# Float32 statistics in the first layer of a two-layer graph network, and its softmax carried as a running average

## The chip, the cores and the metric

The kernel runs on one core of a Trainium2 chip. The metric is the device time of one execution in microseconds (us). The times given are the median of a few executions; one more execution was recorded by the profiler, and all rows below are from that one.

## The reference

There are 100,000 nodes with 128 float32 features each and 25,000 edges, sorted by their target node. Two layers follow each other:

```python
gathered = x[src]                               # layer 0
scores = einsum('ed,d->e', gathered, W0[0])
w = exp(scores - seg_max[dst])
out = segment_sum((w / denom[dst])[:, None] * gathered, dst)
x = layernorm(x + out)
bf = ssp(ssp(basis(edge_weight) @ W1 + b1) @ W2 + b2)   # layer 1
msg = x[src] * edge_attr * bf * cut(edge_weight)
node_h = segment_prod(msg, dst)
x = layernorm(x + ssp(node_h @ W3 + b3))
```

Most nodes have no edge. For these the answer is a layernorm of x, a constant row c added (ssp of a product of ones with W3), and a second layernorm. That is called the dense path below; it covers all 100,000 rows. Rows with edges are computed apart and overwrite their place in the output at the end.

## The kernel before

Edges are laid out in 196 tiles of 128, taken four at a time: 49 quads. The dense path takes 1024 rows at a time, one "octet" of eight 128-row tiles: 98 octets. Every engine has its own program, written out by hand; engines meet only at semaphores, and each engine works strictly in the order in which its program is written.

- **Stage F** (steps i = 0 to 48): octet i of the dense path, and beside it the scores of quad i and the search for where x[src] rows will later be found (`find` on TensorE, `compare_sources` and `use_found` on VectorE).
- **The turn**: a softmax over all edges, run on VectorE, TensorE and ScalarE with rows of 256 edges on 98 partitions. It ends with `bw` (the exponentials) and `rden` (one over the running sum), and with `decay_flat`, the factor by which a running sum is multiplied at each edge (1 or less inside a node, 0 at a node's first edge).
- **Stage S** (steps i = 49 to 99): octet i of the dense path, and beside it the weighted sums of quad i - 49. ScalarE scales the gathered rows by `bw` (`weigh`), TensorE turns them so that edges lie along the free dimension (bank `psX`), VectorE runs a scan over 512 edges (`running_sum`), TensorE turns the result back (`psR`), and VectorE forms U = sum times `rden` plus x[dst] (`node_sums`), which SyncE stores to `node_rows`. GpSimd gathers x[dst] into `xd`.
- **Stage B**: layer 1, 49 quads, and the scatter of the finished rows. The diff doesn't touch it.

The dense path of one octet, in the order of its dependences: the load of x (512 KB) into `xo`; `bn_stats` for eight tiles and small operations that give the variance V (`dense_stats`, `stats_part`); ScalarE's `first_rstd`, which gives one over the deviation and the deviation itself (a row of `stats`); TensorE's `fill`, which copies x into two banks of `D` (four tiles to a bank) by an identity matmul of 512 columns and adds c by a bf16 matmul; ScalarE's `square_sums`; the statistics are turned by TensorE (`transpose_stats`), copied by ScalarE (`copy_stats`), and multiplied by `rhs_sel` into the same two banks (`add_terms`, deviation times c minus the mean); VectorE forms the second variance and scale; ScalarE writes the result with that scale (`dense_out`, first half b=0, then b=1), and SyncE stores it.

In the program before, the statistics go through TensorE in bf16. VectorE splits each of the 32 float32 columns into three bf16 parts by five small operations (`split_stats`: cast, subtract, cast, subtract, cast), so that one bf16 matmul turns them and two bf16 matmuls of 512 columns add the terms.

Two rules of order matter. ScalarE's step i is: `dense_out(i-2, 0)`, `first_rstd(i)`, `dense_out(i-2, 1)`, `second_rstd(i-1)`, `square_sums(i)`, `copy_stats(i)`; in stage S `weigh` comes first. TensorE's step i is `fill(i)` (each half waits for that half of `dense_out(i-2)`), `add_terms(i-1)`, then in stage S the turning of `bx`, then `transpose_stats(i)`, then `find` in stage F or the turning back in stage S. The load of an octet waits for the octet two earlier:

```python
def load_dense(i, slot, half):
    wait_past(sp, bn_done, i - 1)
    wait_past(sp, d_filled[1], i - 1)
```

## Time and profile before

| | us |
|---|---|
| median of 3 executions | 1270.79 (1269.43 to 1277.31) |
| the profiled execution | 1271.13, of which 1269.3 are the span from first to last instruction |
| setup | from 0 to about 35 |
| stage F | from about 35 to 340 |
| the turn | from about 340 to 357 |
| stage S | from 357 to about 700 |
| stage B | from about 704 to 1269 |

Over the whole span VectorE is busy 90%, ScalarE 84%, GpSimd 63%, TensorE's matmuls 57%. These are averages over stages with different limits, so the stages have to be read apart. A matmul record's duration includes its way through the array, so two records that stand in a row overlap; the distance between their starts is what one costs in a stream. The same holds, less strongly, on the other engines. A float32 matmul stands in the trace as two records (x2 for one matmul), a float32 transpose as one.

### The profile page before, as it was taken

How to read it: one execution, taken by the hardware profiler on the slowest of the kernel's cores; microseconds unless marked ns; L12 is line 12 of the kernel's file. 1: busy time of each engine (PE TensorE's matmuls, PEld its weight loads, DVE VectorE, ACT ScalarE, POOL GpSimd, SP SyncE). 2: the span in 40 equal slices, each digit the busy share in tenths (PEclk: the TensorE clock that was granted, in tenths of full speed). 3: DMA queues.
4: the chain of work that ended last, by engine and by line, in shares of the span. 5: the costliest groups of instructions: out<-in, count | busy, mean ns of one | idle time of the engine just before them, and what ended most of it. 6: DMA issues, size and time to landing. Idle time of an engine off the chain costs nothing.

```text
span 1269.3 us, 23562 instructions
## 1 busy us (share of the span) xinstructions
PE 727.8 (57%) x2885; PEld 368.6 (29%) x2915; DVE 1143.2 (90%) x5751; ACT 1069.2 (84%) x4173; POOL 803.8 (63%) x788
## 2 busy tenths in 40 slices
PE   0766677666456666666666255655555555555551
PEld 0333333333222332322322032322333232232330
DVE  6999999999868888888887399999999999999993
ACT  1788888899569999999999378888888889988883
POOL 6777677760005555555555667777777777777634
PEclk9999999999869999999999567667676766768675
DMA  4688888887338878878787433343444444444420
GB/s 136 197 258 257 257 254 258 257 265 221 126 134 266 277 261 273 263 275 273 263 275 240 142 100 112 116 116 119 123 124 124 127 127 125 127 127 128 127 80 30
DMA packets 162495, 233.59 MB, mean 184 GB/s; under 512 B 22551, under 2 KB 102942, under 8 KB 162422
## 3 DMA queue, kind: packets, MB, share of 16 engines
q1 hardware_dynamic: 137334, 194.15, 47.2%
q0 software_dynamic: 25088, 38.81, 11.7%
q14 instruction: 69, 0.57, 0.1%
q8 instruction: 4, 0.07, 0.0%
HBM read 168.40 MB, written 77.09 MB: 193 GB/s over the span
## 4 chain that ended last, share of the span: by engine, by line
POOL 27%; ACT 21%; issue 19%; DVE 17%; DMA 7%; PE 6%; ACTq 1%; SPq 1%; DVEq 0%; POOLq 0%
POOL out_dram L474 15%; POOL gathered L435 12%; ACT work L1061 9%; DMA work<-in_x 6%; ACT ajunk L1038 6%; DVE work L507 4%; PE bank L1205 4%; ACT work L1092 2%; DVE junk L707 2%; DVE junk L695 2%; DVE work L685 1%; ACT work L1045 1%; PE bank L1206 1%; ACT work L1029 1%; ACT work L1028 1%
## 5 line engine op out<-in xcount | busy, mean ns | idle before, releaser
L435 POOL DMA_INDIRECT work<-in_x,xd_idx x196 | 195.5, 997 | 231.3 <-DVE work L802 184.4
L1205 PE MATMUL bank<-work,ident 128*128 128x512 f32 x392 | 235.2, 684 | 172.7 <-ACT work L1061 159.0
L435 POOL DMA_INDIRECT gathered<-node_rows,row_idx x196 | 213.0, 1087 | 68.2 <-issue 68.2
L474 POOL DMA_INDIRECT out_dram<-work,out_idx x196 | 194.2, 991 | 90.0 <-issue 57.3
L435 POOL DMA_INDIRECT gathered<-in_x,src_i x196 | 200.9, 1025 | 67.5 <-issue 60.9
L1038 ACT ACTIVATE ajunk<-bank 128x128 f32<-128x128 f32 x784 | 204.8, 290 | 29.4 <-ACT work L1029 15.5
L1061 ACT ACTIVATE work<-bank,work 128x128 f32<-128x128 f32 x784 | 223.9, 380 | 1.1 <-DVE work L653 0.4
L1303 PE MATMUL bank<-work,w2s 128*128 128x512 f32 x98 | 100.3, 1127 | 215.0 <-DVE work L956 215.0
L507 DVE BATCH_NORM_STATS2 work<-work 128x6 f32<-128x128 f32 x784 | 169.5, 278 | 12.0 <-DMA work<-in_x 10.9
L1038 ACT ACTIVATION_READ_ACCUMULATOR ajunk<-bank 128x1 f32 x784 | 173.4, 221 | 0.0
L1205 PEld LDWEIGHTS bank<-work,ident 128*128 128x128 f32 x392 | 63.7, 201 | 254.9 <-ACT work L1061 162.6
L1121 ACT ACTIVATE work<-work,ones 128x512 f32<-128x512 f32 x147 | 105.8, 720 | 1.7
L1307 PE MATMUL bank<-work,w1s 128*128 128x512 f32 x98 | 92.2, 1045 | 18.2 <-ACT work L1170 18.2
L1119 ACT ACTIVATE work<-work 128x512 f32<-128x512 f32 x147 | 91.6, 623 | 1.7
L1303 PEld LDWEIGHTS bank<-work,w2s 128*128 128x128 f32 x98 | 24.1, 305 | 227.9 <-DVE work L956 128.4
L1314 PEld LDWEIGHTS bank<-w3s,work 128*128 128x128 f32 x392 | 74.3, 264 | 35.2 <-issue 31.7
L1177 ACT ACTIVATE work<-work 128x128 f32<-128x128 f32 x196 | 80.1, 479 | 2.2 <-DVE work L991 2.2
L1092 ACT ACTIVATE work<-gathered,bw 128x128 f32 (+1 forms) x196 | 63.7, 422 | 9.0 <-DVEq L782 8.8
L1314 PE MATMUL bank<-w3s,work 128*128 128x128 f32 x392 | 69.9, 338 | 0.5 <-issue 0.4
L802 DVE SCALAR_TENSOR_TENSOR work<-bank,rden,work 128x128 f32<-128x128 f32 x196 | 67.4, 346 | 1.8 <-PE bank L1288 0.8
L1206 PE MATMUL bank<-c,ones_bf 128*128 128x512 bf16 x169 | 67.6, 400 | 0.0
L945 DVE BATCH_NORM_STATS2 work<-gathered 128x6 f32<-128x128 f32 x196 | 54.0, 276 | 13.6 <-DMA gathered<-node_rows,row_idx 13.6
(208 smaller groups left out, 2085.8 us busy)
## 6 DMA issues: line engine op xcount, KB each, us to landing
work<-in_x SPq DMA_DIRECT2D x98, 512.0 KB
out_dram<-work SPq DMA_DIRECT2D x97, 512.0 KB
work<-in_src_flat SPq DMA_DIRECT2D x49, 256.0 KB, 5.4
work<-decay_flat SPq DMA_DIRECT2D x49, 256.0 KB
node_rows<-work SPq DMA_DIRECT2D x49, 256.0 KB
work<-in_weight_flat SPq DMA_DIRECT2D x49, 256.0 KB, 4.0
work<-cont_flat SPq DMA_DIRECT2D x49, 256.0 KB, 3.9
work<-in_attr SPq DMA_DIRECT2D x48, 256.0 KB, 2.9
```

Source lines behind the costliest of these rows:

```text
L435: nc.gpsimd.indirect_dma_start(dst, None, table, bass.IndirectOffsetOnAxis(ap=idx[:, t:t + 1], axis=0), bounds_check=bound, oob_is_err=Fal ...
L474: nc.gpsimd.indirect_dma_start(out, bass.IndirectOffsetOnAxis(ap=out_idx[:, t:t + 1], axis=0), o[s][:, j, :], None, bounds_check=last_node ...
L507: ins = v.bn_stats(st[s][:, j, :], xo[s][:, j, :])
L1038: qs_c.add(a(ajunk[:, j % 2, :], D[s][j // QUAD][:, (j % QUAD) * P:(j % QUAD + 1) * P], ACT.Square, accum_out=qsum[s][:, j:j + 1]))
L1061: ins = a(oo[s][:, j, :], D[s][b][:, (j % QUAD) * P:(j % QUAD + 1) * P], ACT.Copy, scale=scale[s][:, j:j + 1])
L1092: ins = a(bx[s][:, j, :], G[:, t, :], ACT.Copy, scale=bw[:, t])
L1119: chain.add(a(l, l, ACT.Exp, scale=-1.0))
L1121: chain.add(a(l, l, ACT.Ln, bias=one))
L1205: mm(D[s][b][:, :], ident[:, :], xo[s][:, QUAD * b:QUAD * (b + 1), :], start=True, stop=False)
L1303: mm(Z2[qs][:, :], w2[:, :], h1, start=True, stop=True).then_inc(z2_done, 1)
L1307: mm(Z1[s][:, :], w1[:, :], e0, start=True, stop=True).then_inc(z1_done, 1)
L1314: ins = mm(Z3[qs][:, j * P:(j + 1) * P], prod[qs][:, j * P:(j + 1) * P], w3[:, :], start=False, stop=(j == QUAD - 1))
```

## The change

It has four parts.

1. `stats` is now 17 float32 columns (8 deviations, 8 of twice the mean, one of ones). `split_stats` is gone. TensorE turns the 17 columns as float32, ScalarE copies 17 rows, and `add_terms` is two float32 matmuls of 17 rows by 512 columns against a float32 `rhs_sel`. Its constants are built by other setup operations of VectorE.
2. The turn divides on the edge side. It computes bw = weight over running sum, and decay = (sum before this edge) over (sum with it), so that the scan carries an average instead of a sum; `rden` is gone. `decay_flat` can be stored only when this division is done, at the end of the turn, where it was stored right after ScalarE's exponential before.
3. `weigh` moves from ScalarE (four activations of 128 columns) to VectorE (one product of 512 columns). ScalarE no longer waits for the end of the turn.
4. x[dst] is added by TensorE: an identity matmul of `xd` opens the bank `psR`, and the four transposes of the scan's result become four accumulating float32 matmuls. `node_sums` on VectorE is now one copy of 512 columns. The gather of `xd` waits for `r_T` instead of `u_ready`.

The core of the diff:

```diff
-    TERMS = 3 * 4 * OCT
+    TERMS = 2 * OCT + 1
-        rhs_sel = sb("rhs_sel", [P, OCT, F], BF16)
+        rhs_sel = sb("rhs_sel", [TERMS, OCT, F])
             def gather_nodes(q):
-                wait_past(pool, u_ready, q - 1)
+                wait_past(pool, r_T, q - 1)
-                twice_mean = stats[s][:, 3, :]
+                twice_mean = stats[s][:, OCT:2 * OCT]
+                wait_past(dve, stat_T, i - 1)
-                split_stats(i, s, lambda n: use_found(k, n + 1) if n < QUAD - 1 and live(k, NO) else None)
+                if live(k, NO):
+                    for j in range(1, QUAD):
+                        use_found(k, j)
-            soft.link(v.tensor_scalar(den_c[:, :], den_c[:, :], 1e-20, None, ALU.max))
-            soft.link(v.reciprocal(den_c[:, :], den_c[:, :]))
-            assert soft.n == 20
+            soft.add(v.tensor_scalar(da_c[:, :], den_c[:, :], 1e-20, None, ALU.max))
+            soft.link(v.tensor_tensor(den_c[:, :], den_c[:, :], bw_c[:, :], ALU.subtract))
+            soft.link(v.reciprocal(da_c[:, :], da_c[:, :]))
+            soft.add(v.tensor_tensor(bw_c[:, :], bw_c[:, :], da_c[:, :], ALU.mult))
+            soft.link(v.tensor_tensor(decay_c[:, :], den_c[:, :], da_c[:, :], ALU.mult))
+            v.sem_inc(decay_ready, 1)
+            assert soft.n == 23
-            def node_sums(q, s, h, j):
-                ins = v.scalar_tensor_tensor(U[s][:, j, :], psR[:, j * P:(j + 1) * P],
-                                             rden[:, bass.ds(QUAD * q + j, 1)], xd[s][:, j, :],
-                                             ALU.mult, ALU.add)
+            def weigh(q, s):
+
+                wait_past(dve, bx_T, q - 1)
+                v.tensor_tensor(bx[s], G[:, QUAD * q:QUAD * q + QUAD, :],
+                                bw[:, QUAD * q:QUAD * q + QUAD].unsqueeze(2).to_broadcast([P, QUAD, F]),
+                                ALU.mult).then_inc(bx_ready, 1)
+
+            def node_sums(q, s, h):
+
+                dve.wait_ge(r_T, q + 1)
+                wait_past(dve, u_stored[s], 16 * h)
+                v.tensor_copy(U[s].rearrange("p a b -> p (a b)"), psR[:, :]).then_inc(u_ready, 1)
-            def weigh(q, s):
-                wait_past(act, bx_T, q - 1)
-                for j in range(QUAD):
-                    t = bass.ds(QUAD * q + j, 1)
-                    ins = a(bx[s][:, j, :], G[:, t, :], ACT.Copy, scale=bw[:, t])
-                ins.then_inc(bx_ready, 1)
             def transpose_stats(i, s):
-                pe.wait_ge(c_split, SPLIT_OPS * (i + 1))
+                pe.wait_ge(c_r, 3 * i + 3)
+                pe.wait_ge(c_var, VAR_OPS * (i + 1))
                 wait_past(pe, stat_copied, i)
-                mm(psT[:, 0:P], parts[s], ident_bf[:, :], start=True, stop=True).then_inc(stat_T, 1)
+                nc.tensor.transpose(psT[0:TERMS, 0:P], stats[s][:, 0:TERMS], ident[:, :]).then_inc(stat_T, 1)
                     pe.wait_ge(scan_done, q + 1)
+                    pe.wait_ge(xd_in[qs], 64 * (qh + 1))
                     wait_past(pe, u_ready, q)
+                    mm(psR[:, :], ident[:, :], xd[qs], start=True, stop=False)
                     for j in range(QUAD):
-                        ins = nc.tensor.transpose(psR[:, j * P:(j + 1) * P], RT[qs][:, j * P:(j + 1) * P],
-                                                  ident[:, :])
+                        ins = mm(psR[:, j * P:(j + 1) * P], RT[qs][:, j * P:(j + 1) * P], ident[:, :],
+                                 start=False, stop=(j == QUAD - 1))
                     ins.then_inc(r_T, 1)
```

On TensorE one step in the middle of stage S stands so before (L1205 and L1206 are `fill`, L1218 `add_terms`, L1279 the turning of `bx`, L1211 the statistics, L1288 the turning back):

```order
L1205 MATMUL bank<-work,ident 128x512
L1206 MATMUL bank<-c,ones_bf 128x512
L1205 MATMUL bank<-work,ident 128x512
L1206 MATMUL bank<-c,ones_bf 128x512
L1216 ISA
L1218 MATMUL bank<-rhs_sel,work 128x512 x2
L1276 REGISTER_ALU
L1279 MATMUL bank<-ident,work 128x128 x4
L1209 ISA
L1211 MATMUL bank<-ident_bf,work 128x128
L1288 MATMUL bank<-ident,work 128x128 x4
```

And the same step now (L1161 and L1162 are `fill`, L1175 `add_terms`, L1234 the turning of `bx`, L1168 the statistics, L1243 the new matmul of `xd`, L1245 the turning back):

```order
L1161 MATMUL bank<-work,ident 128x512
L1162 MATMUL bank<-c,ones_bf 128x512
L1161 MATMUL bank<-work,ident 128x512
L1162 MATMUL bank<-c,ones_bf 128x512
L1173 ISA
L1175 MATMUL bank<-rhs_sel,work 128x512 x2
L1231 REGISTER_ALU
L1234 MATMUL bank<-ident,work 128x128 x4
L1165 ISA
L1166 ISA
L1168 MATMUL bank<-ident,work 17x128
L1243 MATMUL bank<-work,ident 128x512
L1245 MATMUL bank<-ident,work 128x128 x4
```

The order of the steps is the same; one matmul of 512 columns is new, and the two of `add_terms` are float32.

On VectorE a step of stage S stands so before, from the first product of `node_sums` (L802) to the last of the split operations (L665 to L677):

```order
L802 SCALAR_TENSOR_TENSOR work<-bank,rden,work 128x128
L646 SCALAR_TENSOR_TENSOR work<-work,cneg 128x8
L802 SCALAR_TENSOR_TENSOR work<-bank,rden,work 128x128
L649 TENSOR_TENSOR work<-work 128x8
L665 CAST work<-work 128x32
L802 SCALAR_TENSOR_TENSOR work<-bank,rden,work 128x128
L668 TENSOR_TENSOR work<-work 128x32
L802 SCALAR_TENSOR_TENSOR work<-bank,rden,work 128x128
L671 CAST work<-work 128x32
L507 BN_STATS work<-work 128x6 x2
L674 TENSOR_TENSOR work<-work 128x32
L507 BN_STATS work<-work 128x6 x2
```

And the same place now (L770 is `weigh`, L778 the copy of `node_sums`, L501 `bn_stats`, L643 the second scale):

```order
L770 TENSOR_TENSOR work<-gathered,bw 128x512
L636 SCALAR_TENSOR_TENSOR work<-work,cneg 128x8
L778 COPY work<-bank 128x512
L639 TENSOR_TENSOR work<-work 128x8
L501 BN_STATS work<-work 128x6 x4
L643 TENSOR_TENSOR work<-work 128x8
L501 BN_STATS work<-work 128x6 x4
```

The copy now stands ahead of L639, whose result `second_rstd` on ScalarE waits for, and the whole copy waits for the turning back on TensorE.

## Rows read from the trace of the kernel before

**Rows 1.** Two stretches: length, busy PE, PEld, DVE, ACT, POOL, clock, DMA share, GB/s
```profile
50.00:289.00 239.00, 167.12 (x949) 80.23 (x966) 234.58 (x1722) 213.31 (x1152) 173.90 (x170) 0.96 0.84 258
400.00:674.00 274.00, 173.99 (x685) 80.94 (x682) 231.58 (x1204) 261.59 (x1370) 160.42 (x162) 0.98 0.80 269
```

**Rows 2.** `copy_stats`, once per octet: count, duration, first and last start in four stretches
```profile
L1053 ACT ACTIVATE work<-bank x39: 293/328/331, 50.8 to 288.3; 128x128 bf16<-128x128 f32 x39
...
L1053 ACT ACTIVATE work<-bank x8: 328/328/330, 288.3 to 330.2; 128x128 bf16<-128x128 f32 x8
...
L1053 ACT ACTIVATE work<-bank x41: 286/327/330, 400.7 to 673.4; 128x128 bf16<-128x128 f32 x41
...
L1053 ACT ACTIVATE work<-bank x11: 286/328/330, 455.6 to 523.1; 128x128 bf16<-128x128 f32 x11
```

**Rows 3.** Stage S, ScalarE in order of time: start, us, engine, line
```profile
482.65 0.29 ACT L1053 ACTIVATE work<-bank 128x128 bf16<-128x128 f32 x1
482.86 1.28 ACT L1092 ACTIVATE work<-gathered,bw 128x128 f32 x4
484.04 1.11 ACT L1061 ACTIVATE work<-bank,work 128x128 f32<-128x128 f32 x4
```

**Rows 4.** Stage S, TensorE in order of time, the same step
```profile
486.78 1.13 PE L1205 MATMUL bank<-work,ident 128*128 128x512 f32 x2 [0.17 <-ACT work L1061]
...
487.96 0.59 PE L1218 MATMUL bank<-rhs_sel,work 128*128 128x512 bf16 x2
488.39 0.60 PE L1279 MATMUL bank<-ident,work 128*128 128x128 f32 x4
488.82 0.22 PE L1211 MATMUL bank<-ident_bf,work 128*128 128x128 bf16 x1
```

**Rows 5.** TensorE: a float32 matmul that didn't wait, and one at half clock
```profile
41.86 1.02 PE L1205 MATMUL bank<-work,ident 128*128 128x512 f32 x2
42.72 0.38 PE L1206 MATMUL bank<-c,ones_bf 128*128 128x512 bf16 x1
...
443.84 2.04 PE L1205 MATMUL bank<-work,ident 128*128 128x512 f32 x2 [0.83 <-ACT work L1061]
```

**Rows 6.** Stage F, all engines in order of time: from one load to the next
```profile
174.97 0.49 SPq L308 DMA_DIRECT2D work<-in_x  x1
...
181.33 1.64 DVE L507 BATCH_NORM_STATS2 work<-work 128x6 f32<-128x128 f32 x8 [0.47 <-DMA work<-in_x]
...
184.10 0.30 ACT L1045 ACTIVATE work<-work,epst 128x8 f32<-128x8 f32 x1 [0.65 <-DVE work L526]
...
185.84 1.13 PE L1205 MATMUL bank<-work,ident 128*128 128x512 f32 x2 [1.21 <-ACT work L1061]
187.41 0.33 SPq L308 DMA_DIRECT2D work<-in_x  x1
```

**Rows 7.** From the turned statistics on TensorE to their copy on ScalarE
```profile
365.11 0.22 PE L1211 MATMUL bank<-ident_bf,work 128*128 128x128 bf16 x1
...
365.37 0.28 ACT L1053 ACTIVATE work<-bank 128x128 bf16<-128x128 f32 x1 [0.29 <-PE bank L1211]
```

**Rows 8.** Stage B: eight records of four float32 matmuls, and a product on VectorE
```profile
907.55 0.68 DVE L915 TENSOR_TENSOR work<-work 128x512 f32<-128x512 f32 x1
...
917.46 1.20 PE L1314 MATMUL bank<-w3s,work 128*128 128x128 f32 x8
```

**Rows 9.** Stage S, all engines: one load of x, and the work that waits for it
```profile
488.44 0.35 SPq L308 DMA_DIRECT2D work<-in_x  x1
...
493.62 0.49 DVE L507 BATCH_NORM_STATS2 work<-work 128x6 f32<-128x128 f32 x2 [0.24 <-DMA work<-in_x]
...
495.82 1.27 DVE L794 TENSOR_TENSOR_SCAN work<-work,bank 128x512 f32<-128x512 f32 x1
```

**Rows 10.** The turn, in order of time: the first load of stage S, and ScalarE
```profile
349.90 0.37 SPq L308 DMA_DIRECT2D work<-in_x  x1
...
356.85 1.28 ACT L1092 ACTIVATE work<-gathered,bw 128x128 f32<-128x128 f32 x4 [8.80 <-DVEq L782]
```

More of the change, by code:

```diff
@@ L492, in _ @@
             ch.add(v.memset(zero_c[:, :], 0.0))
-            for padded in (dhigh, drest, dfirst, parts[0], parts[1]):
+            for padded in (dhigh, drest, dfirst):
                 ch.add(v.memset(padded, 0.0))
@@ L611, in _ @@
             ch.settle()
-            ch.link(v.tensor_scalar(blk[:, :], blk[:, :], last3[:, :], None, ALU.add))
+            for j in range(OCT):
+                ch.add(v.scalar_tensor_tensor(rhs_sel[:, j, :], ones[0:TERMS, :], halves[:, j:j + 1], rhs_sel[:, j, :],
+                                              ALU.mult, ALU.add))
+            ch.settle()
             for k in range(3):
-                part, left = rhs_sel[:, k, :], crow if k == 0 else ctmp
-                ch.link(v.tensor_copy(part, left[:, :]))
-                ch.add(v.scalar_tensor_tensor(ctmp2[:, :], part, ident[:, k:k + 1], ctmp2[:, :],
+                part, left = b3part, crow if k == 0 else ctmp
+                ch.link(v.tensor_copy(part[:, :], left[:, :]))
+                ch.add(v.scalar_tensor_tensor(ctmp2[:, :], part[:, :], ident[:, k:k + 1], ctmp2[:, :],
@@ L654, in second_scale @@
                 var2.end()
-            def split_stats(i, s, between):
-                dve.wait_ge(c_r, 3 * i + 3)
-                dve.wait_ge(c_var, VAR_OPS * (i + 1))
-                wait_past(dve, stat_T, i - 1)
-                split.begin(i)
-                n = 4 * OCT
-                a0, a1, a2 = (parts[s][:, k * n:(k + 1) * n] for k in range(3))
-                whole = stats[s].rearrange("p a b -> p (a b)")
-                split.add(v.tensor_copy(a0, whole))
-                between(0)
-                split.settle()
-                split.add(v.tensor_tensor(rest1[s], whole, a0, ALU.subtract))
-                between(1)
-                split.settle()
-                split.add(v.tensor_copy(a1, rest1[s]))
-                between(2)
-                split.settle()
-                split.add(v.tensor_tensor(rest2[s], rest1[s], a1, ALU.subtract))
-                between(3)
-                split.settle()
-                split.add(v.tensor_copy(a2, rest2[s]))
-                split.end()
             def compare_sources(q, s, h):
@@ L811, in step_a2 @@
                 qn, sn, hn_ = back(i, s, h, NQ + 2)
+                qw, sw, hw = back(i, s, h, NQ)
                 def sums(n):
-                    if live(qn, NQ):
-                        node_sums(qn, sn, hn_, n)
+                    if n == 0 and live(qw, NQ):
+                        weigh(qw, sw)
+                    if n == 1 and live(qn, NQ):
+                        node_sums(qn, sn, hn_)
                 def more(n):
@@ L831, in step_a2 @@
                     sums(1)
-                if live(i, NO):
-                    split_stats(i, s, more)
-                else:
-                    more(0)
-                    more(1)
+                for n in range(4):
+                    more(n)
                 if live(k, NO):
@@ L1217, in add_terms @@
                 for b in range(2):
[L1218 removed]
+                    ins = mm(D[s][b][:, :], statsT[s], rhs_sel[0:TERMS, QUAD * b:QUAD * (b + 1), :], start=False, stop=True,
                              skip_group_check=True)
@@ L1261, in _ @@
             mm(E2[0:H, 0:1], carry_row[0:1, 0:H], e1_, start=True, stop=True).then_inc(soft_pe, 1)
-            pe.wait_ge(soft_dve, 20)
-            for bank, src in ((E0, bw_c), (E1, den_c)):
-                for g in range(2):
-                    nc.tensor.transpose(bank[:, g * H:(g + 1) * H], src[:, g * P:(g + 1) * P], eh
-                                        ).then_inc(soft_pe, 1)
+            pe.wait_ge(soft_dve, 23)
+            for g in range(2):
+                nc.tensor.transpose(E0[:, g * H:(g + 1) * H], bw_c[:, g * P:(g + 1) * P], eh).then_inc(soft_pe, 1)
             def step_a2(i, s, h):
```

61 lines of the change are left out of this document (16 added, 45 removed).

## The prediction

> **What bounds the kernel now.** I read the stages apart first. Busy shares by stretch [rows 1]: in stage F VectorE is busy 98% (234.6 of 239 us), in stage S ScalarE 95% (261.6 of 274). Stage B isn't touched and counts as unchanged. Next the pace, from one instruction that runs once per octet [rows 2]: stage F takes 6.25 us an octet while the gathers run (237.5 us for 38), 5.99 in its last seven steps, and stage S 6.82 (272.7 us for 40), of which 6.75 where nothing disturbs it (67.5 us for 10).
>
> A busy share of 98% seems to say that stage F is bound by VectorE. The rows in order of time say that there is a second bound beside it. Start at the load of an octet [rows 6]: 6.36 us later bn_stats, which had waited for it, begins; 2.77 later ScalarE's first_rstd, which had waited for the variance; 1.74 later the second half of fill, which had waited for ScalarE's output; 1.57 later the load of the octet after next. This circle is 12.44 us and serves two octets: 6.22 an octet. Nothing in it is changed by the edit. VectorE's work and this **load loop** run at the same pace.
>
> In stage S the bound is plainly ScalarE. Its weigh costs 1.18 us of each step (482.86 to 484.04 [rows 3]), and it alone falls from ScalarE's list.
>
> **What the change puts on TensorE.** A float32 matmul of 512 columns costs 0.86 us in a stream (41.86 to 42.72 [rows 5]), and more where it starts after a wait: the second half of fill takes 1.18 up to add_terms (486.78 to 487.96 [rows 4]), of which its bf16 matmul has 0.22, so 0.96. The two bf16 matmuls of add_terms cost 0.43 together (487.96 to 488.39 [rows 4]). Now they are float32: 1.72. The new matmul of xd costs 0.96. The four transposes cost 0.43 (488.39 to 488.82); the four float32 matmuls in their place are eight records, 1.20 us in all with about 0.27 for the last one's way through [rows 8], so about 0.13 apart: 1.0. TensorE's own step in stage S becomes: fill 1.08 (0.86 and 0.22) and 1.18 (the second half waits), add_terms 1.72, bx 0.43, statistics 0.11, xd 0.96, back 1.0, together **6.5 us**. Before it was 3.7 (fill as now, 0.43, 0.43, 0.11, 0.43) and never the bound.
>
> That 17 rows of float32 cost as much as 128 no row shows. The bounds are 0.43 us (the bf16 pair) and 1.92 (two that start after a wait). I take 1.72, since the row nearest to it is the one that streams the same 512 float32 columns.
>
> **The statistics loop.** Longer matmuls make a circle that had slack. From the turned statistics: to ScalarE's copy 0.26 us (365.11 to 365.37 [rows 7]), 0.31 with a float32 record that is 0.05 longer; from the copy to the second half of fill 4.13 us before, of which weigh's 1.18 goes: 2.95 [rows 3, 4]; fill to add_terms 1.18 (486.78 to 487.96); add_terms 1.72; bx 0.43; and the next statistics are turned. Sum **6.59 us** in stage S; in stage F, without bx, **6.16**. With add_terms at 0.43 it was 4.9 and hidden.
>
> **The load loop in stage S** also grows, since TensorE's back-turning now stands in it: load to bn_stats 5.18 us, bn_stats to the end of the scan 3.47 (493.62 to 497.09 [rows 9]), less about 0.4 of split operations and their waits; 0.06; xd and back 1.96; first half of fill 1.07; second half to the next load 1.66 (486.78 to 488.44 [rows 4, 9]). That is 13.0 us for two octets, **6.5**.
>
> **VectorE.** It loses five small operations per step (their order in the program is in the text ahead; together at most 1 us) and in stage S four products of 128 columns, and gains weigh, 0.68 us by a product of the same shape [rows 8], and a copy of 512 columns from PSUM, between 0.6 (the same, started in a stream) and 1.0. No PSUM copy of this size stands in the rows. The Trainium skill (VectorE: DVE Perf Modes, The TRN2 errata) gives a PSUM read of float32 120 cycles and one per element at 0.96 GHz; as an estimate that is 0.66 us, and no run shows it yet. Stage S today has 5.76 us of VectorE's busy time a step (231.6 of 274 us at 6.82 [rows 1]); minus up to 1 and minus four products of about 0.28, plus 0.68 and at most 1.0, that is 5.3 to 5.8, under the circles above. ScalarE falls to 6.75 - 1.18 = 5.6. So VectorE's gain of stage F and ScalarE's of stage S both meet the next bound almost at once.
>
> **The sum**, against the profiled execution's 1271.13 us (span 1269.3 and 1.8 around it; it is 0.3 above the median):
> - Stage F with gathers: the load loop at 6.22 stays, the statistics loop is 6.16. 38 steps of 6.25 become 6.22: -1.
> - Its last eight steps, 5.99 by VectorE alone: the statistics loop at 6.16 takes over: +1.4.
> - The turn. ScalarE no longer idles 8.8 us until bw is ready and then weighs for 1.2 [rows 10], so TensorE's first fill, which waits for ScalarE's output behind that, starts some 2 us earlier. But the first load of stage S (349.90 [rows 10]) stands on SyncE behind the store of decay, which now waits for the division: that ends near 356, when bw is nearly ready, and with some 2 us for the store the load moves 8 us, to about 358. By 5.18 us its octet lands at 363. I take -1, between -3 and +3.
> - Stage S: three circles at 6.5, 6.5 and 6.59. Circles so close disturb each other, so I take 6.65 instead of 6.82 for 48 steps: -8.
> - The last quad of stage S: xd and back are 1.3 us longer, the copy 0.4 shorter: +1.
> - The setup exchanges small operations of VectorE for about as many: 0.
> Together -8: about **1263 us**. I put the forecast at 1262.
>
> **The clock.** The granted clock is 0.96 in stage F and 0.98 in stage S [rows 1]: at two levels, 2.4 and 1.2 GHz, that is about 19 and 11 us at the half. A float32 fill then takes 2.04 instead of 1.13 us [rows 4, 5], and stage S loses 2.7 us in 40 steps by it (6.82 against 6.75). My sum holds full clock, since TensorE's idle gaps nearly vanish in stage S. The Trainium skill (TensorE: Matmul & The Clock Gate, Part 4: PE-mode transpose) says that transposes don't raise the clock as matmuls do; the change turns four transposes a step into matmuls, which by that rule also speaks for full clock, and no row here shows it.
>
> **Rivals.**
> 1. The clock dips as often as before. Then nearly all the time at half is on the path and half of it is lost: (19 + 11)/2 = 15 us. 1277. For it: stage F, with TensorE busier (70% against 64%), has the lower clock. Against it: the gaps get shorter. 15%.
> 2. Slower: the load becomes the bound of stage S. Its place is SyncE's wait for fill of the octet two earlier, and fill moves behind xd and back. It decides once the load takes over 5.5 us; at stage F's 6.36 [rows 6] the circle is 14.2, 7.1 an octet, 48 times 0.3 over today's 6.82: +14, in all about 1286. For it: the traffic per step is higher than in stage F (269 against 258 GB/s). Against it: at that traffic it lands in 5.18 today. 13%.
> 3. Faster: 17 rows cost near the lower bound, 0.43. Both statistics loops vanish; the load loops stay at 6.22 and 6.5. Stage S 6.5, the last steps of stage F 5.6 (5.99 less some 0.4): 1263 - 7 - 4 = 1252. For it: fewer rows. Against it: the columns that are streamed are the same. 12%.
> 4. Neither loop binds where I see them and stage F falls to VectorE's 5.6, stage S to 6.3: 1215. Against it: the load loop was measured step by step. 5%.
>
> **How the numbers follow.** My forecast has 45%, with its own range 1255 to 1270; the rivals have 15, 13, 12 and 5; the remaining 10% are waits that I don't see, of either sign. A measurement of this kernel can tell about 1% from no change, 12.7 us, which is 1258 and 1283 here. Faster by over 1%: rivals 3 and 4, a quarter of the forecast's own spread and some of the rest, 0.33. Slower by over 1%: rival 2 and some of the rest, 0.17. Within 1%: 0.50. The range takes in the clock and load rivals and most of the faster one: 1247 to 1288.
>
> **What the changed profile would show.** In stage F: the copy of the statistics paces at 6.15 to 6.25, VectorE falls from 98 to about 90% busy, and it waits for the load of x or for ScalarE's second_rstd. In stage S: ScalarE idles about 1 us a step before its copy of the statistics, waiting for TensorE; TensorE is the busiest engine; add_terms' two matmuls start 0.86 apart; the pace is 6.5 to 6.75; the clock is 1.00. The first load of stage S starts near 358. Stage B keeps its length. I am wrong if the two matmuls start at another distance, if the load of x takes over 5.5 us in stage S, or if the clock stays below 1.

## The result and the profile after

| | before | after |
|---|---|---|
| median, 4 executions each on the same chip | 1272.57 us | 1324.40 us (1320.59 to 1327.63) |
| ratio | | 1.0403, 95% interval 1.0357 to 1.0448 |
| span of the profiled execution | 1269.3 | 1318.8 |

The kernel became 4% slower, by 52 us; I had predicted 10 us faster, and the time lies far above my range.

Where the 49.5 us between the two spans lie is read from the start times of `copy_stats`, which runs once per octet in both kernels:

| from, to | before | after | difference | predicted |
|---|---|---|---|---|
| start to octet 0 | 40.3 | 40.9 | +0.6 | 0 |
| stage F, octets 0 to 47 | 289.9 | 325.0 | +35.1 | about 0 |
| the turn, octets 47 to 50 | 42.9 | 42.5 | -0.4 | -1 |
| stage S, octets 50 to 97 | 321.2 | 332.9 | +11.7 | -8 |
| to the end | 575.0 | 577.5 | +2.5 | +1 |

Two groups of this instruction in the profile after, first in stage F, then in stage S (count, shortest/median/longest ns, first and last start), answer to [rows 2]:

```profile
L1026 ACT ACTIVATE work<-bank x48: 249/266/268, 40.9 to 365.9; 17x128 f32<-17x128 f32 x48
...
L1026 ACT ACTIVATE work<-bank x48: 266/266/267, 408.4 to 741.3; 17x128 f32<-17x128 f32 x48
```

That is 6.92 us an octet in F and 7.08 in S. The two stretches of [rows 1], after (length, busy PE, PEld, DVE, ACT, POOL, clock, DMA share, GB/s):

```profile
50.00:289.00 239.00, 210.74 (x921) 91.75 (x922) 197.18 (x1387) 187.10 (x1032) 172.24 (x170) 0.91 0.79 238
400.00:674.00 274.00, 267.05 (x952) 125.78 (x950) 207.46 (x881) 207.33 (x1145) 148.38 (x149) 0.98 0.75 254
```

VectorE fell from 98% to 83% busy in F, ScalarE from 95% to 76% in S. Both gains of the change are there, and nobody uses them: TensorE is the busiest engine of both stages. The page's clock line says how TensorE fares; each digit stands for 33 us:

```profile
PEclk9998979979978999999999866867777676767775
```

It has nine 9s in a row in stage S (429 to 725 us), but has 7s and an 8 in stage F: TensorE was at 1.2 GHz for 54.6 us between octets 0 and 47, and for 20.5 us before.

**Stage F, in order of time.** TensorE and ScalarE around two copies of the statistics (start, us, engine, line):

```profile
211.03 1.02 PE L1175 MATMUL bank<-rhs_sel,work 17*128 17x512 f32 x2
211.97 0.28 PE L1168 MATMUL bank<-ident,work 128*17 128x128 f32 x1
...
212.30 0.27 ACT L1026 ACTIVATE work<-bank 17x128 f32<-17x128 f32 x1 [0.77 <-PE bank L1168]
212.87 1.14 ACT L1034 ACTIVATE work<-bank,work 128x128 f32<-128x128 f32 x4 [0.30 <-issue]
...
215.61 1.13 PE L1161 MATMUL bank<-work,ident 128*128 128x512 f32 x2 [0.21 <-ACT work L1034]
...
216.88 1.98 PE L1175 MATMUL bank<-rhs_sel,work 17*128 17x512 f32 x4
...
218.79 0.28 PE L1168 MATMUL bank<-ident,work 128*17 128x128 f32 x1
...
219.12 0.27 ACT L1026 ACTIVATE work<-bank 17x128 f32<-17x128 f32 x1 [0.77 <-PE bank L1168]
219.29 0.85 ACT L1034 ACTIVATE work<-bank,work 128x128 f32<-128x128 f32 x3
```

Follow it round. The statistics turned at 211.97, copied at 212.30; `dense_out` should start 0.17 later, as it does behind the copy at 219.12 (219.29), but here it starts 0.57 later, and the profile names no one whom ScalarE waits for ("issue"). The second half of `fill` follows at 215.61, `add_terms` at 216.88, the next turned statistics at 218.79. This step took 6.82 us, the next 6.39, and so on in turn.

**A step at half clock.** The same circle, 30 us earlier:

```profile
185.23 1.91 PE L1161 MATMUL bank<-work,ident 128*128 128x512 f32 x2
186.94 0.63 PE L1162 MATMUL bank<-c,ones_bf 128*128 128x512 bf16 x1
187.50 3.78 PE L1175 MATMUL bank<-rhs_sel,work 17*128 17x512 f32 x4
191.21 0.40 PE L1168 MATMUL bank<-ident,work 128*17 128x128 f32 x1
```

`add_terms` takes 3.71 us instead of 1.91 (187.50 to 191.21) and the halves of `fill` are longer too; since they stand in the circle, the step took 10.47.

**Stage S, TensorE**, which answers to [rows 4], and the copy that follows:

```profile
525.02 1.13 PE L1161 MATMUL bank<-work,ident 128*128 128x512 f32 x2
...
525.99 0.38 PE L1162 MATMUL bank<-c,ones_bf 128*128 128x512 bf16 x1
...
526.30 1.98 PE L1175 MATMUL bank<-rhs_sel,work 17*128 17x512 f32 x4
...
528.21 0.66 PE L1234 MATMUL bank<-ident,work 128*128 128x128 f32 x4
528.70 0.27 PE L1168 MATMUL bank<-ident,work 128*17 128x128 f32 x1
528.81 1.02 PE L1243 MATMUL bank<-work,ident 128*128 128x512 f32 x2
529.01 0.27 ACT L1026 ACTIVATE work<-bank 17x128 f32<-17x128 f32 x1 [1.25 <-PE bank L1168]
...
529.67 1.05 PE L1245 MATMUL bank<-ident,work 128*128 128x128 f32 x8
530.76 0.69 DVE L778 COPY work<-bank 128x512 f32<-128x512 f32 x1 [0.76 <-PE bank L1245]
```

ScalarE waits 1.25 us for the turned statistics: the statistics loop sets the pace of S. Its steps alternate between 6.87 and 7.31. The x4 of `add_terms` above, taken apart from its second and from its third record on:

```profile
526.83 1.45 PE L1175 MATMUL bank<-rhs_sel,work 17*128 17x512 f32 x3
...
527.26 1.02 PE L1175 MATMUL bank<-rhs_sel,work 17*128 17x512 f32 x2
```

The first record starts at 526.30, so the second follows 0.53 behind it, the third 0.43 behind that, the fourth 0.43 later again (527.69), and the next matmul 0.52 behind the fourth.

### The profile page after: what moved, and what is told of

Same layout as the page of the kernel before. It is cut to its first block, busy times and chain, and to the rows that moved or that the text cites. A ratio compares the mean times of both kernels' runs of the same rounds, so it can differ in the third digit from the quotient of the medians.

```text
span 1318.8 us, 23662 instructions
## 1 busy us (share of the span) xinstructions
PE 941.1 (71%) x3403; PEld 457.4 (35%) x3403; DVE 1107.0 (84%) x5168; ACT 1010.9 (77%) x3977; POOL 801.1 (61%) x788
## 4 chain that ended last, share of the span: by engine, by line
PE 28%; POOL 26%; issue 17%; ACT 16%; DVE 8%; DMA 3%; ACTq 1%; SPq 0%; DVEq 0%; POOLq 0%
POOL out_dram L468 15%; ACT work L1034 12%; PE bank L1175 12%; POOL gathered L429 11%; PE bank L1161 9%; DMA work<-in_x 2%; PE bank L1234 2%; PE bank L1162 2%; DVE work L501 1%; ACT work L1018 1%; PE bank L1168 1%; ACT work L1020 1%; DVE junk L673 1%; DMA gathered<-node_rows,row_idx 0%; PE bank L1243 0%
## 5 line engine op out<-in xcount | busy, mean ns | idle before, releaser
L1161 PE MATMUL bank<-work,ident 128*128 128x512 f32 x392 | 235.0, 683 | 63.1 <-ACT work L1034 42.2
L1034 ACT ACTIVATE work<-bank,work 128x128 f32<-128x128 f32 x784 | 219.6, 359 | 13.5 <-issue 6.5
L1175 PE MATMUL bank<-rhs_sel,work 17*128 17x512 f32 x392 | 199.3, 628 | 0.0
L501 DVE BATCH_NORM_STATS2 work<-work 128x6 f32<-128x128 f32 x784 | 164.9, 278 | 23.8 <-DMA work<-in_x 23.0
L1161 PEld LDWEIGHTS bank<-work,ident 128*128 128x128 f32 x392 | 67.1, 209 | 144.2 <-ACT work L1034 108.2
L1026 ACT ACTIVATE work<-bank 17x128 f32<-17x128 f32 x98 | 26.1, 266 | 106.3 <-PE bank L1168 106.3
L1175 PEld LDWEIGHTS bank<-rhs_sel,work 17*128 17x128 f32 x392 | 66.5, 188 | 113.3 <-issue 57.1
L778 DVE COPY work<-bank 128x512 f32<-128x512 f32 x49 | 33.9, 692 | 67.4 <-PE bank L1245 67.4
L1162 PE MATMUL bank<-c,ones_bf 128*128 128x512 bf16 x196 | 78.7, 401 | 0.0
```

The lines of the kernel that those rows point to most:

```text
L501: ins = v.bn_stats(st[s][:, j, :], xo[s][:, j, :])
L1034: ins = a(oo[s][:, j, :], D[s][b][:, (j % QUAD) * P:(j % QUAD + 1) * P], ACT.Copy, scale=scale[s][:, j:j + 1])
L1161: mm(D[s][b][:, :], ident[:, :], xo[s][:, QUAD * b:QUAD * (b + 1), :], start=True, stop=False)
L1162: mm(D[s][b][:, :], ones_bf[:, :], c3[:, :, :], start=False, stop=True).then_inc(d_filled[b], 1)
L1175: ins = mm(D[s][b][:, :], statsT[s], rhs_sel[0:TERMS, QUAD * b:QUAD * (b + 1), :], start=False, stop=True, skip_group_check=True)
```

## The experiments

Three theories were put against each other. **Theory 1**: the circle through float32 `add_terms` sets the pace of both stages, and ScalarE's turning of its loop of two steps lies in it. **Theory 2**: stage F is slow by the granted clock. **Theory 3**: the averaging part (xd, turning back, copy) makes stage S slow. Differences below are between medians, against the kernel before on the same chip. Pace: F octets 0 to 47, S octets 50 to 97; in brackets the step that is repeated while nothing disturbs it, where there is one (the clean step); last the time of F at half clock, in us. Pace and clock are read from the one profiled execution of each run.

| run | us | before | difference | pace F | pace S | half clock in F |
|---|---|---|---|---|---|---|
| before | 1272.6 | 1272.6 | 0 | 6.17 (5.99) | 6.83 (6.72/6.77) | 21 |
| after | 1324.4 | 1272.6 | +51.8 | 6.92 (6.39/6.82) | 7.08 (6.87/7.31) | 55 |
| e1_act_unrolled | 1304.0 | 1266.8 | +37.1 | 6.77 (6.38) | 6.86 (6.86) | 58 |
| e2_stats_only | 1470.0 | 1266.8 | +203.2 | 7.01 (6.39/6.82) | 10.23 | 68 |
| e3_average_only | 1267.4 | 1266.8 | +0.6 | 6.14 | 6.87 (6.78/6.94) | 24 |
| e4_bf16_terms | 1258.2 | 1266.8 | -8.6 | 6.05 | 6.62 | 27 |
| e5_stats_first | 1292.2 | 1269.4 | +22.8 | 6.70 (6.38) | 6.65 (6.51) | 61 |
| e6_stats_first_unrolled | 1274.8 | 1269.4 | +5.4 | 6.31 (6.14) | 6.71 (6.51) | 21 |
| e7_average_xd_first | 1248.2 | 1269.4 | -21.2 | 6.11 (5.99) | 6.44 (6.28) | 17 |
| e8_filled_gaps | 1282.9 | 1269.4 | +13.5 | 6.35 (6.38) | 6.86 (6.86) | 0 |
| e10_terms_first | 1310.0 | 1267.6 | +42.4 | 6.74 (5.84) | 7.03 (6.55) | 89 |
| e11_f32_best | 1289.5 | 1267.6 | +21.9 | 6.71 (5.75) | 6.80 (6.55) | 92 |
| e12_average_best | 1247.8 | 1267.6 | -19.8 | 6.15 | 6.48 (6.28) | 24 |
| e13_before_unrolled | 1267.8 | 1267.6 | +0.2 | 6.15 (6.00) | 6.83 (6.55) | 24 |
| e14_terms_first_filled | 1266.9 | 1269.9 | -3.0 | 6.12 (5.75) | 6.85 (6.55) | 14 |
| e15_average_filled | 1247.2 | 1269.9 | -22.7 | 6.11 (5.99) | 6.45 (6.28) | 0 |

### ScalarE written out (e1_act_unrolled)

```diff
-            sweep(act, *A1, dense_step)
+            straight(A1[0], A1[3], dense_step)
```

and the same for A2.

> The changed kernel, with ScalarE's steps of stages F and S written out one after another instead of as a loop of two steps; nothing else differs. Theory 1 (the statistics loop sets the pace, and every second octet it also holds 0.43 us in which ScalarE turns its loop around): the 6.39 / 6.82 alternation of stage F and the 6.87 / 7.31 of stage S both become the shorter value, so 24 x 0.43 = 10 us less in each stage: about 1304. Theory 2 (stage F is slow by the granted clock) and theory 3 (stage S is slow by TensorE's new matmul and the way through VectorE's copy): ScalarE isn't on the path, its start after a wait doesn't count, about 1324, and the alternation stays.

The alternation is gone in both stages, and every clean step is the shorter one. The difference to before fell by 14.7 us (20 expected). In the traces stage S gave 10.4 us, as expected, and stage F 6.9, where the time at half clock was 58 us instead of 55. The circle can now be read in a step without anything odd in it:

```profile
223.51 0.27 ACT L1026 ACTIVATE work<-bank 17x128 f32<-17x128 f32 x1 [0.92 <-PE bank L1168]
...
226.39 1.12 PE L1161 MATMUL bank<-work,ident 128*128 128x512 f32 x2 [0.22 <-ACT work L1034]
227.35 0.38 PE L1162 MATMUL bank<-c,ones_bf 128*128 128x512 bf16 x1
227.66 1.98 PE L1175 MATMUL bank<-rhs_sel,work 17*128 17x512 f32 x4
229.57 0.28 PE L1168 MATMUL bank<-ident,work 128*17 128x128 f32 x1
...
229.89 0.27 ACT L1026 ACTIVATE work<-bank 17x128 f32<-17x128 f32 x1 [0.92 <-PE bank L1168]
```

2.88 + 1.27 + 1.91 + 0.32 = 6.38.

### Each half of the change alone (e2_stats_only, e3_average_only)

e2 is the kernel before with part 1 of the change, e3 the kernel before with parts 2 to 4.

> The kernel before with float32 statistics alone; the sum is still carried unnormalised and ScalarE still weighs. Theory 1: the statistics loop holds float32 add_terms everywhere. Stage F is as in the changed kernel, about 35 us more than before, and in stage S weigh's 1.18 us is back in the loop, 7.09 + about 1.0 = 8.1 us an octet, 48 x 1.25 = 60 us more than before: about 1366. Theory 3 (the averaging part costs the time): stage F and stage S stay near 6.2 and 6.8, about 1272 to 1290.

> The kernel before with the running average, weigh on VectorE and x[dst] by TensorE alone; the statistics go through bf16 as before. Theory 1: the statistics loop is short (4.9 us), stage F stays at 6.25, and stage S goes to its load loop, about 6.5: 48 x 0.3 = 15 us less than before, about 1257. Theory 3: the matmul of xd and the copy are the cost, stage S is 7 us or more an octet, about 1285.

Stage F answers to part 1 alone: 7.01 with it, 6.14 without. Theory 3 is refuted for F. In S, e2 missed by far, on the side of theory 1: 10.23 us an octet instead of 8.1. The clock line goes with it:

```profile
PEclk9998988899776666666666665676767676767675
```

and TensorE in one of its steps:

```profile
603.04 2.04 PE L1171 MATMUL bank<-work,ident 128*128 128x512 f32 x2 [2.25 <-ACT work L1027]
...
605.30 1.91 PE L1171 MATMUL bank<-work,ident 128*128 128x512 f32 x2
...
607.57 2.24 PE L1185 MATMUL bank<-rhs_sel,work 17*128 17x512 f32 x4
...
609.75 0.65 PE L1246 MATMUL bank<-ident,work 128*128 128x128 f32 x4
```

With `weigh` back on ScalarE, TensorE waits 2.25 us a step for `dense_out`, and 321 of the 481 us of S are at 1.2 GHz. The second half of `fill` and `add_terms` take 2.27 and 2.18 us here, 1.28 and 1.91 in stage S of the kernel after. That the waits bring the clock down here is a reading; no run filled them.

e3 is the same as before (ratio 1.0005, 0.999 to 1.0019), where 1257 was expected: S stays at 6.87 though its statistics loop is short. A second circle shows in its trace, which I had not priced at all:

```profile
539.95 1.27 DVE L796 TENSOR_TENSOR_SCAN work<-work,bank 128x512 f32<-128x512 f32 x1
...
541.28 1.12 PE L1276 MATMUL bank<-work,ident 128*128 128x512 f32 x2 [1.69 <-DVE work L796]
...
542.24 1.05 PE L1278 MATMUL bank<-ident,work 128*128 128x128 f32 x8
...
543.33 0.69 DVE L809 COPY work<-bank 128x512 f32<-128x512 f32 x1 [0.64 <-PE bank L1278]
...
546.73 1.28 DVE L796 TENSOR_TENSOR_SCAN work<-work,bank 128x512 f32<-128x512 f32 x1
```

Scan, xd's matmul, turning back, copy, the rest of VectorE's list, scan: 6.78 us.

### add_terms in bf16 (e4_bf16_terms)

```diff
-        rhs_sel = sb("rhs_sel", [TERMS, OCT, F])
+        rhs_sel = sb("rhs_sel", [TERMS, OCT, F], BF16)
-        statsT = take2(P, parts=TERMS)
+        statsT = take2(P // 2, parts=TERMS, dt=BF16)
```

> The changed kernel, but the turned statistics and the table that add_terms multiplies them by are kept in bf16, so that add_terms is two bf16 matmuls of 17 rows; this leaves out the low bits of the deviations, the means and c, the rest is computed as in the changed kernel. Theory 1: add_terms falls from 1.9 to 0.43 us and leaves the statistics loop with slack. Stage F goes to the load loop, 6.2 us an octet, stage S to about 6.5, and ScalarE's loop turn is hidden again: 35 to 40 us less in F, 25 less in S, about 1260. Theory 2: the clock of stage F falls as in the changed kernel and stage F stays over 6.6: about 1300. Theory 3: stage S stays at 7.1, about 1285 at best.

1258.2, as theory 1 had it. `add_terms` takes 0.53 us here (its two matmuls start 0.23 apart, and the next one 0.30 behind the second), F paces at 6.05 and S at 6.62. All 52 us that the change lost, and 9 more, hang on the length of these two matmuls. This version gives up precision, so it is no candidate.

### The statistics turned first (e5_stats_first, e6_stats_first_unrolled)

```diff
+                transpose_stats(i, s)
                 if live(k, NO):
                     add_terms(k, ks)
-                transpose_stats(i, s)
```

in F, and alike in S. e6 has ScalarE written out too.

> The changed kernel with one step moved on TensorE: the statistics of octet i are turned right behind fill(i), ahead of add_terms(i-1), in both stages. The float32 add_terms still costs 1.9 us, but no longer stands between fill and the next turned statistics. Theory 1: the statistics loop falls to about 4.5 us in F and S, stage F goes to its load loop (6.05 to 6.2, where it was 6.92 with the clock's dips), stage S to TensorE's own sum, about 6.65 (it was 7.08), and ScalarE's loop turn is hidden: 36 + 20 us less than the changed kernel, about 1265. Theory 2: the clock in F is what is wrong, and the longer matmuls bring it down wherever they stand: F stays over 6.5, about 1290 or more. Theory 3 for S (xd and turning back): S stays at 7.1, about 1285.

> The kernel of the run before with ScalarE's steps of F and S written out. Theory 1: ScalarE now has slack ahead of the statistics, so its loop turn isn't on the path any more, and writing it out gives under 3 us, where it gave 20 us in the changed kernel. If the loop turn is a cost of ScalarE's wherever it stands, another 10 to 20 us go.

Stage S went to 6.51 a clean step; TensorE has no gap in it, so this is its own sum. Stage F missed. In e5 its clean step stayed at 6.38 and its pace at 6.70, with 61 us at half clock, and the 1292 us are what theory 2 had named, not theory 1's 1265. In e6 the clean step is 6.14, still not the load loop's, and e6 saved 17.4 us against e5 where under 3 were expected: the loop turn was still in the path. ScalarE's row in F of e6 says which circle is left:

```profile
221.59 1.98 PE L1175 MATMUL bank<-rhs_sel,work 17*128 17x512 f32 x4
...
223.61 1.14 ACT L1034 ACTIVATE work<-bank,work 128x128 f32<-128x128 f32 x4 [0.72 <-PE bank L1175]
...
226.41 1.13 PE L1161 MATMUL bank<-work,ident 128*128 128x512 f32 x2 [0.26 <-ACT work L1034]
```

`dense_out` of an octet needs its `add_terms`, and the next `add_terms` stands behind the `fill` that waits for `dense_out`. The edit took the turning and copying of the statistics out of the circle, not the expensive term. Theory 1 had named the wrong member as the gate.

### The matmul of xd ahead of the scan (e7_average_xd_first)

```diff
-                    pe.wait_ge(scan_done, q + 1)
                     pe.wait_ge(xd_in[qs], 64 * (qh + 1))
                     wait_past(pe, u_ready, q)
                     mm(psR[:, :], ident[:, :], xd[qs], start=True, stop=False)
+                    pe.wait_ge(scan_done, q + 1)
```

on e3.

> The running average alone (bf16 statistics), with TensorE's matmul of xd issued ahead of its wait for the scan instead of behind it. In the running average alone stage S paced at 6.86, and VectorE stood idle 0.8 us a step before its copy from the bank, since scan, xd's matmul (0.96), turning back and copy form a circle with VectorE's own list. If that circle sets the pace: the matmul leaves it, VectorE's idle time of 0.8 goes, and stage S falls to between 6.0 (VectorE's busy time of a step) and 6.4: 22 to 40 us less than 1267, about 1238. If the load or ScalarE sets the pace of S: no change, about 1267, and VectorE waits elsewhere.

S fell from 6.87 to 6.44 an octet, 20 us in 47 steps, just short of the 22 to 40 us that were expected (the time named, 1238, was 10 too low). So this second circle did set the pace of e3. This kernel beats both the one before and the one after (ratio to before 0.9833, 0.9809 to 0.9858). VectorE is now busy 259 of 274 us in S, and the wait before its copy is nearly gone:

```profile
400.00:674.00 274.00, 224.48 (x976) 116.81 (x976) 259.27 (x1173) 236.45 (x1270) 167.96 (x169) 1.00 0.86 281
```

### TensorE's gaps filled (e8_filled_gaps)

```diff
                 find(i, s, 1)
+                for _ in range(2):
+                    mm(psR[:, :], ones_bf[:, :], c3[:, :, :], start=True, stop=True)
```

on e1.

> The changed kernel with ScalarE's steps written out (1304 us, of stage F's 318 us 58 at half clock), and in each step of stage F two more bf16 matmuls of 512 columns behind find, into a bank that nobody reads; they take 0.43 us of the 0.44 in which TensorE waits for ScalarE there. If the idle gaps of TensorE bring the clock down, the half-clock stretches of F vanish and its pace goes from 6.77 to 6.38, 18 us less: about 1286. If more work brings it down, F gets slower, 1304 or more. If TensorE's idle time there isn't what it seems, the two matmuls add up to 0.43 a step, 1304 to 1325.

Two matmuls a step whose result nobody reads made the kernel 23.6 us faster against before (+37.1 to +13.5); in the traces 19.5 of it lie in stage F. Stage F of e1 and of e8:

```profile
50.00:289.00 239.00, 217.81 (x946) 94.43 (x945) 199.48 (x1408) 189.28 (x1055) 172.86 (x170) 0.91 0.78 240
```

```profile
50.00:289.00 239.00, 229.47 (x1092) 96.50 (x1092) 212.15 (x1503) 200.79 (x1122) 173.35 (x170) 1.00 0.82 253
```

No stretch at half clock is left in F, and every step is 6.38. So it is TensorE's idle gaps (0.44 and 0.22 us a step in e1), not its work, that bring the clock down here, and theory 2 is right for that part of F. The size of the gaps alone doesn't tell: in stage S of e3 TensorE waits 1.69 us once a step, and only 7 of 323 us are at half clock.

### add_terms ahead of fill (e10_terms_first, e11_f32_best, e14_terms_first_filled)

```diff
+                if live(k, NO):
+                    add_terms(k, ks)
                 fill(i, s, h)
-                if live(k, NO):
-                    add_terms(k, ks)
```

in F, and alike in S. e11 adds xd first and ScalarE written out; e14 adds the two filling matmuls to that.

> The changed kernel with add_terms(i-1) issued ahead of fill(i) on TensorE instead of behind it, in F and S; nothing else differs. With the statistics turned first, stage F fell only from 6.38 to 6.14 a clean step, and ScalarE then waited 0.72 us for add_terms before dense_out. So the circle is refined: add_terms, both halves of dense_out (2.6 to 2.95 us), second half of fill (1.18), add_terms again; turning and copying the statistics only adds 0.25 to it. Moved ahead of fill, add_terms (1.9) runs while ScalarE writes the first half of the output (it would end some 2.2 us after the copy, and the first half of fill 3.25 after it, where it was bound at 2.95), and the circle is 4.7 us. Then F goes to the load loop, 6.05 to 6.2, and S to TensorE's own sum, the 6.51 of a clean step with the statistics first: 36 + 26 us less than the changed kernel, about 1258. Rival: the load loop or the granted clock held F at 6.14 and over: F stays at 6.3 to 6.7, 1265 to 1285.

> The kernel of the run before, with xd's matmul issued ahead of the wait for the scan too, and ScalarE's steps written out. TensorE's own sum of 6.51 in stage S holds it whatever the order, so the matmul gives nothing; ScalarE has slack, so writing it out gives at most 3 us: 1252 to 1258. If it falls under 1248, the order of the matmuls counted after all.

> Float32 statistics, add_terms ahead of fill, xd's matmul first and ScalarE written out (1289; stage F's clean steps are 5.75, its mean 6.71 with 92 us at half clock), and in each step of stage F two more bf16 matmuls of 512 columns behind find, into a bank that nobody reads. If the clock alone eats the gain: no half-clock stretch in F, 5.75 to 5.85 an octet, 47 x 0.9 = 42 us less, about 1247. If the load of x (6.05 to 6.2 an octet in the kernels with a short circle) holds F once the clock is full: 1260 to 1265. If the two matmuls lengthen the circle instead: 1280 or more.

e10 and e11 missed in their times (1310 and 1289; about 1258 and 1252 to 1258 were expected). In F the clean step is 5.84 and 5.75, below the 6.14 of e6 and below the 6.05 that was expected of the load loop. So `add_terms` was in the circle as the refined reading had it, and the load isn't bound to 6.05; what sets 5.75 isn't shown. In S the clean step is 6.55 (6.51 expected), but the means are 7.03 and 6.80. And they have the most time at half clock, 89 and 92 us, and steps of 7.4 us in it. e11's stage F, then e14's:

```profile
50.00:289.00 239.00, 221.49 (x953) 104.34 (x970) 203.47 (x1432) 190.50 (x1077) 173.34 (x170) 0.86 0.80 243
```

```profile
50.00:289.00 239.00, 232.80 (x1128) 106.81 (x1127) 217.54 (x1541) 208.10 (x1162) 172.53 (x170) 0.97 0.83 259
```

With filled gaps F goes from 6.71 to 6.12, 27 us less, and the difference to before falls by 24.9 (42 expected). What is late now shows in the waits of e14's stretch 50 to 289 (waiting instruction, releaser, us in total, times, longest):

```profile
DVE work L501 <- DMA work<-in_x: 19.5, 30, 1.5
```

```profile
ACT work L1018 <- DVE work L521: 12.3, 24, 0.8
```

VectorE waits for the load of x and ScalarE for the variance behind it. VectorE's wait was as long in e8 (22.2 us) and did no harm there; ScalarE's was 0.2 us, once. So the load loop seems to have come up, the middle of the three cases. Writing out and xd first together gave e11 20.5 us over e10, where at most 3 were expected; which of the two gave it wasn't tried.

The waits of VectorE in stage S, 400 to 674 us, of e10 and then of e14:

```profile
DVE work L501 <- DMA work<-in_x: 27.6, 30, 1.6
...
DVE work L501 <- DMA work<-in_x: 46.5, 41, 2.1
```

In the kernel after it is 6.3 us. With `add_terms` ahead of `fill`, `fill` ends later in TensorE's step, and the load of the octet after next waits for that `fill`. In e10 the steps of S over 7.2 us, all 14 at full clock, have a wait of 1.3 us for x on average, those at the clean step 0.14. So the late load goes with the long steps; no run moved it.

### Controls (e12_average_best, e13_before_unrolled, e15_average_filled)

e12 is e7 with ScalarE written out, e13 the kernel before with it, e15 is e7 with five filling matmuls.

> The running average with bf16 statistics and xd's matmul first (1248), with ScalarE's steps written out. VectorE is busy 95% of stage S and 98% of F there, ScalarE 86 and 90: under the refined theory ScalarE's loop turn isn't on the path: 1244 to 1249. If it falls by 10 us or more, ScalarE's turn is a cost in every version.

> The kernel before with ScalarE's steps of F and S written out, a control for the loop turn of 0.43 us. In stage F VectorE and the load pace, in stage S ScalarE is busy 95% and runs from instruction to instruction; its steps differ by 0.05 (6.72 and 6.77), so the turn is hidden or a small part: 0 to 2.5 us less, about 1267. If the turn costs 0.43 on two octets wherever ScalarE is the bound: 10 us less, about 1258.

> The running average with bf16 statistics and xd's matmul first (1248), with five bf16 matmuls of 512 columns behind find in each step of stage F (1.08 us, where TensorE waits 1.4 for ScalarE), into a bank that nobody reads. Stage F has 17 us at half clock there and a mean of 6.11 against clean steps of 5.99, VectorE busy 98%. If the dips lie on the path: they vanish, and up to 47 x 0.12 = 6 us go, 1242 to 1246. If VectorE hides them: 1248.

e12 and e13 are equal to what they were made from. e13's ratio of 1.0000 (0.9989 to 1.0011) hides two things: its clean step in S fell from 6.75 to 6.55, 9 us in 47 steps, but every fourth is about 7.68, with 41 us of S at half clock (17 before). So where ScalarE is the bound its loop's seam does cost some 0.4 in two octets, as the second case had it, and the steps at half clock took the gain back. e15 has no half clock in F (17 us in e7) and yet paces at 6.11, as e7: where VectorE is busy 98%, the dips cost nothing.

## Why the prediction was wrong

The step that failed is the statistics loop: its terms for `add_terms` and for ScalarE's loop, and the full clock that the sum took for granted. I had found the circle and said that it would bind; it came out 0.8 us longer in F and 0.5 in S than I had reckoned. Two of the three signs by which I said I would be wrong are in the profile: the distance of the two matmuls (0.96 instead of 0.86) and a clock below 1 (0.91 in F).

- **add_terms, 1.72.** Measured 1.91, just inside my bounds. The row that I took as the nearest, a 128-row matmul in a stream, is right for what a record costs: those of 17 rows start 0.43 apart, as those of 128 do (41.86 to 42.72 for two, [rows 5]). What I left out are the edges: 0.10 more behind the first record, as where a matmul starts after a wait, and 0.09 more behind the last, which stands in the bf16 matmuls of e4 too. The Trainium skill (TensorE: Matmul & The Clock Gate, Why this matters for your kernels) says that a single matmul with few rows takes as long as one with 128; by the records' distance, 0.43 in both cases, the trace agrees.
- **The statistics loop, 6.16 and 6.59.** Without loop turn it is 6.38 and 6.87. In S: 2.88 from copy to fill (2.95 forecast), 1.28 to add_terms (1.18), 1.91 (1.72), 0.49 for bx (0.43), 0.31. Sum +0.28; in F +0.22. That is 10 us in F and 13 in S against these two sizes.
- **ScalarE's loop turn** has no term in my sum. It costs 0.43 every second octet, 10 us in each stage of the trace after. Before, VectorE hid it in F, and in S it lay unseen in the 6.75 (e13: 6.55). I had not asked what stands at the seam of a loop. The Trainium skill (Runtime: NRT & Kernel Launch, Instruction fetch mechanics) says that a taken branch breaks the sequential prefetch of instructions and stalls where its target isn't already held. The alternation that goes away in e1 fits that; that it is the fetch, no run here shows.
- **The clock.** I assumed full clock because gaps would nearly vanish. In S that held (2.6 us at half between octets 50 and 97). In F the gaps stayed, since TensorE waits for ScalarE twice a step, and 55 us at half cost 14.6: 325.0 less 47 steps at the mean of 6.39 and 6.82. Before, the dips fell beside VectorE's work. Rival 1 had this mechanism, with 15 us and a chance of 15%, but it left the loops at my sizes and had 19 us at half in F, not 55; that its 15 us nearly match is chance. My sentence that speaks for full clock, since four transposes become matmuls, bears on stage S alone. In F the exchange goes the other way, one bf16 matmul for a float32 transpose of 17 columns, and no run shows what it does to the clock.
- **VectorE and the averaging part.** The copy takes 0.69 (0.6 to 1.0; the estimate of 0.66 from the Trainium skill's VectorE: DVE Perf Modes, The TRN2 errata, agrees), weigh 0.68, xd 0.86 (0.96 forecast). VectorE left the 98% for 83% (about 90 forecast). The load loop, which I had as the bound of F at 6.22, wasn't: with a short circle F has clean steps of 5.75 and means of 6.05 to 6.15. I had taken the load's 6.36 from one of the few that VectorE waited for (8 waits between 50 and 289 us). TensorE's own sum in S, forecast at 6.5, shows bare in e5: 6.51. That it fits is in part luck: add_terms was 0.19 longer, and xd and the turning back each 0.1 shorter. What I missed is the circle scan, xd, turning back, copy; it was covered in the kernel after, and alone it holds e3 at 6.78.
- **The turn.** The first load of S came 27.0 us behind octet 47 instead of 19.7, 7.3 later (8 forecast), and the sum of -0.4 (-1 forecast) holds.
- **Rival 2** (the load binds S) didn't come: the load takes 5.5 us, 519.73 to 525.25, right at the limit I had set, with the circle at 6.87 above it. **Rivals 3 and 4** would have needed a cheap add_terms; e4 shows that world: 8.6 us faster, less than half of rival 3's 19.

The account of F in the trace after: 47 steps at 6.16 are 289.5; loop sizes +10.8, loop turn +10.1, clock +14.6 (the rest above the clean steps) make 325.0. On the chip: writing out took 15 us off the whole, filling the gaps another 24, and 13.5 remain. Of these the traces show 9.5: stage F is 8.7 us and stage S 1.4 us longer than before, at steps of 6.38 and 6.86 against means of 6.17 and 6.83, and the other stretches together are 0.6 shorter.

**The long steps of S.** In the kernels whose circle is short (e4, e5, e6, e10, e11, e14) single steps hold S at 6.62 to 7.03 where the clean step is 6.51 or 6.55. They are of two kinds. Eleven of the twelve over 8 us have 3 us or more at half clock, as e11's of 9.11 (the granted clock stands behind the instruction counts of each engine, 0.81):

```profile
593.40:602.50 9.10, 8.29 (x25) 4.12 (x26) 6.68 (x28) 5.56 (x32) 3.99 (x4) 0.81 0.73 218
```

Those of 7 to 8 us are for the most part at full clock and go with a late load of x, as shown for e10. **Still open**: what brings the clock down in those single steps, whether the late load causes the others, and what e11 owes to which of its two edits.

## What to carry to other kernels

When an edit makes the members of a circle longer, add up the whole circle with each price taken from the slowest plausible row, and include the seam of each engine's loop where that engine lies in the circle. A full clock is a result, not a premise: ask whether TensorE will still have a gap in each step, and whether the time at half clock lies beside other work or in the circle. Two halves of a change should be tried apart: here one half alone lost 203 us, and the other, with one matmul moved ahead of a wait, gains 20 to 23 (1247.2 to 1248.2 in its three versions).

## What the runs showed of the hardware

- Useless matmuls can be worth 24 us. With waits of 0.44 and 0.22 us in steps of 6.38, 58 of the 318 us of F were at 1.2 GHz (e1); with two matmuls of 0.43 us in all in each step, none (e8). A single wait of 1.69 us a step in S of e3 went with 7 us of 323.
- In e2 TensorE waits 2.25 us a step in S, runs at 1.2 GHz in two thirds of it, and its longer matmuls stretch the circle to 10.2 us; every step of S between octets 50 and 97 has a part at half clock. That each keeps the other up is a reading.
- The records of a float32 matmul of 17 rows by 512 columns start 0.43 us apart, as those of 128 rows; two such matmuls take 1.91 us with their edges, 1.72 without.
- The seam of ScalarE's loop costs 0.43 us each time when ScalarE lies in the circle; with the loop unrolled it is gone (e1), and where VectorE is the bound it costs nothing (e7 against e12).
